# Two graph layers on one core: adjacency loads by quarters, group rows loaded from another queue, one activation table set, and a new order of the attention tiles

## The diff under test

SP loads each row tile by four transfers of 2048 columns (1 MB) instead of one of 8192; PE waits for all four. SP also issues `load_rows` for the groups, behind the row tiles 15, 22, 40 and 56, and POOL no longer does. ACT loads one table set, which has the logarithm, the exponential and the copies, at its start; before, each logarithm and each exponential behind another function had a load ahead of it (147 in all). `l_sum` has a column for each of 4 tiles, so exponents wait for the closing of tile q-4 rather than q-2, and DVE's wait for the exponents of tile q-2 goes. In a step DVE makes the scores of the step's tiles ahead of closing those of the step before. ACT loads a tile's record one step ahead, not two. `STEP` and `BEHIND` have new numbers: q0 at step 19 (18 before), q31 at 61 (64), q47 at 70 (78), q62, the last, at 81 (90); from q31 to q46 two tiles stand in most steps.

```diff
--- before.py
+++ after.py
@@ -57,6 +57,9 @@
 HUB_KEEP = 400
 GSTEP = 32
 BUFS = 4
+CHUNKS = 4
+
+LOADS = [15, 22, 40, 56]
 RECORDS = 8
 RESULTS = 8
 
@@ -103,12 +106,12 @@
 
 
 
-STEP = [18, 19, 20, 20, 21, 21, 22, 22, 23, 23, 24, 24, 25, 25, 26, 26, 39, 43, 45, 47, 48, 50, 52, 53, 54, 56,
...
-BEHIND = [5, 6, 8, 8, 10, 10, 12, 12, 16, 16, 16, 16, 16, 16, 16, 16, 20, 21, 23, 24, 25, 26, 27, 28, 29, 30, 31,
...
+STEP = [19, 19, 20, 20, 21, 21, 22, 22, 23, 23, 24, 24, 25, 25, 26, 26, 39, 43, 45, 46, 47, 48, 49, 50, 51, 52,
...
+BEHIND = [6, 6, 8, 9, 11, 11, 13, 13, 16, 16, 16, 16, 16, 16, 16, 16, 20, 21, 23, 24, 25, 26, 27, 28, 29, 31, 31,
...
 LAST = STEP[-1] + 2
 AT_STEP = {n: [q for q in range(NR) if STEP[q] == n] for n in range(-3, LAST + 1)}
 SCATTER_BEHIND = {n: [q for q in range(NR) if BEHIND[q] == n] for n in range(NR)}
@@ -288,7 +291,7 @@
         prob = [sb(f"prob{i}", [P, 49]) for i in range(2)]
...
-        l_sum = [sb(f"l_sum{i}", [P, 1]) for i in range(2)]
+        l_sum = sb("l_sum", [P, BATCH])
...
@@ -378,20 +381,41 @@
 
         @block.sync
         def _(sp):
-            sp.dma_start(a_buf[:, 0, :], adj[STREAM[0] * P:(STREAM[0] + 1) * P, :]).then_inc(s_a[0], 16)
+            def load_tile(n):
+                for c in range(CHUNKS):
+                    cols = slice(c * (N // CHUNKS), (c + 1) * (N // CHUNKS))
+                    sp.dma_start(a_buf[:, n % 2, cols], adj[STREAM[n] * P:(STREAM[n] + 1) * P, cols]).then_inc(
+                        s_a[n % 2], 16)
+
+            def load_rows(g):
+                a, n, _ = GROUPS[g]
+                if g == 0:
+                    sp.wait_ge(s_constants, 1)
+                    for i in range(2):
+                        sp.wait_ge(s_tab[i], 16 * (BATCHES // 2))
+                elif g >= 2:
+                    sp.wait_ge(s_rec, 16 * sum(m for _, m, _ in GROUPS[:g - 1]))
+                sp.dma_start(rec[g][:, :, 0:D], x[a * P:(a + n) * P, :].rearrange(
+                    "(t p) c -> p t c", p=P)).then_inc(s_recin, 16)
+                sp.dma_start(rec[g][:, :, D:LISTS], h_table[a * P + 1:(a + n) * P + 1, :].rearrange(
+                    "(t p) c -> p t c", p=P)).then_inc(s_recin, 16)
+
+            load_tile(0)
...
+            load_tile(1)
...
             for n in range(2, T):
                 sp.wait_ge(s_packed, n - 1)
-                sp.dma_start(a_buf[:, n % 2, :], adj[STREAM[n] * P:(STREAM[n] + 1) * P, :]).then_inc(s_a[n % 2], 16)
+                load_tile(n)
+                if n in LOADS:
+                    load_rows(LOADS.index(n))
...
@@ -532,21 +556,10 @@
...
-            def load_rows(g):
-                a, n, _ = GROUPS[g]
-                pool.dma_start(rec[g][:, :, 0:D], x[a * P:(a + n) * P, :].rearrange(
-                    "(t p) c -> p t c", p=P)).then_inc(s_recin, 16)
-                pool.dma_start(rec[g][:, :, D:LISTS], h_table[a * P + 1:(a + n) * P + 1, :].rearrange(
-                    "(t p) c -> p t c", p=P)).then_inc(s_recin, 16)
-
             for b in range(BATCHES):
                 pool.wait_ge(s_row, b + 1)
                 pool.dma_start(h_table[b * BATCH * P + 1:(b + 1) * BATCH * P + 1, :].rearrange(
                     "(u p) c -> p u c", p=P), stage[b % 2][:]).then_inc(s_tab[b % 2], 16)
-            for i in range(2):
-                pool.wait_ge(s_tab[i], 16 * (BATCHES // 2))
-            pool.wait_ge(s_constants, 1)
-            load_rows(0)
             pool.wait_ge(s_neutral, 1)
             pool.dma_start(h_table[0:1, :], neutral[0:1, :]).then_inc(s_tabn, 16)
             pool.wait_ge(s_tabn, 16)
@@ -558,8 +571,6 @@
                 for i in range(n):
                     pool.indirect_dma_start(records[g], bass.IndirectOffsetOnAxis(rank[:, g, i:i + 1], 0),
                                             rec[g][:, i, :], None).then_inc(s_rec, 16)
-                if g < 3:
-                    load_rows(g + 1)
                 pool.wait_ge(s_rec, 16 * sum(m for _, m, _ in GROUPS[:g + 1]))
                 pool.dma_start(srec[g][:], records[g][:, LISTS:].rearrange("(t p) c -> p t c", p=P)).then_inc(
                     s_srec, 16)
@@ -727,10 +738,10 @@
             def exponents(q):
                 k = A_SLOTS[q] + 1
                 act.wait_ge(s_e, q + 1)
-                if q >= 2:
-                    act.wait_ge(s_att, q - 1)
+                if q >= BATCH:
+                    act.wait_ge(s_att, q - BATCH + 1)
                 act.activation(prob[q % 2][:, 0:k], e_sc[q % 2][:, 0:k], ACT.Exp, bias=m_neg[q % 2][:, 0:1],
-                               accum_out=l_sum[q % 2][:, 0:1]).then_inc(s_p, 1)
+                               accum_out=l_sum[:, q % BATCH:q % BATCH + 1]).then_inc(s_p, 1)
 
             def tile_normalize(q):
                 c = q % BATCH
@@ -789,6 +800,7 @@
                 act.wait_ge(s_hstep[l], t * 8 + 7)
                 act.activation(hub_y[:], psV[0][:, D:2 * D], ACT.Copy, scale=hub_rstd[:, 0:1]).then_inc(s_hstep[l], 1)
 
+            act.preload_act_table_set("natural_log_exp_and_others")
             copy_words(0)
             for n in range(LAST + 1):
                 if n + 1 in DENSE_STEP:
@@ -814,7 +826,7 @@
                 if n == 13:
                     act.wait_ge(s_rT, 1)
                     act.activation(r_colT[:], psH[0][0:T, 0:P], ACT.Copy).then_inc(s_rTsb, 1)
-                for q in AT_STEP[n + 2] if n + 2 <= LAST else []:
+                for q in AT_STEP[n + 1] if n < LAST else []:
                     load_record(q)
                 for q in AT_STEP[n]:
                     exponents(q)
@@ -867,7 +879,7 @@
             def pack(n):
                 if n >= 2:
                     pe.wait_ge(s_drained, n - 1)
-                pe.wait_ge(s_a[n % 2], 16 * (n // 2 + 1))
+                pe.wait_ge(s_a[n % 2], 16 * CHUNKS * (n // 2 + 1))
                 for h in range(2):
                     rows = a_half[:, n % 2, h * 4 * WORDS:(h + 1) * 4 * WORDS, 1].rearrange(
                         "p (g k n) -> p g k n", k=PLANES, n=P)
@@ -1255,8 +1267,6 @@
                 if i == 0:
                     dve.wait_ge(s_srec, 16 * (g + 1))
                     dve.tensor_tensor(flags[:, T + q:T + q + n], srec[g][:, :, LEN], slot_no[:, q:q + n], ALU.is_gt)
-                if q >= 2:
-                    dve.wait_ge(s_p, q - 1)
                 dve.wait_ge(s_rows[q % BUFS], A_COUNT[q])
                 dve.tensor_scalar(e_raw[:, 0:k], ring[:, at:at + k, D], s, None, ALU.add)
                 dve.tensor_scalar(e_raw[:, k:k + 1], srec[g][:, i, RS:RS + 1], s, None, ALU.add)
@@ -1290,7 +1300,7 @@
                 c = q % BATCH
                 row = trec[:, q % RECORDS, 0:D]
                 dve.wait_ge(s_summed, q + 1)
-                dve.reciprocal(l_inv[:], l_sum[q % 2][:])
+                dve.reciprocal(l_inv[:], l_sum[:, c:c + 1])
                 dve.drain()
                 dve.scalar_tensor_tensor(row, psH[q % 2][:, 0:D], l_inv[:, 0:1], row, ALU.mult, ALU.add)
                 dve.drain()
@@ -1305,7 +1315,7 @@
                 if c == 0:
                     if l == 0:
                         dve.wait_ge(s_hin[0], 32)
-                        dve.wait_ge(s_a[1], 16 * (T // 2))
+                        dve.wait_ge(s_a[1], 16 * CHUNKS * (T // 2))
                     else:
                         dve.wait_ge(s_hin[1], (t + 1) * 48)
                 r = a_buf[:, 0, c * WORDS:(c + 1) * WORDS]
@@ -1376,10 +1386,10 @@
                     mean_row()
                 if n in (15, 30, 46, 62):
                     classify((15, 30, 46, 62).index(n))
+                for q in AT_STEP[n]:
+                    scores(q)
                 for q in AT_STEP[n - 1]:
                     close(q)
-                for q in AT_STEP[n]:
-                    scores(q)
                 for q in AT_STEP[n]:
                     scale_rows(q)
                 if HUB_SCORES <= n < HUB_SCORES + PLANES:
```

More of the change, by code:

```diff
@@ L101 @@
 C_COUNT = [a + b for a, b in zip(gather_counts(C_SLOTS), C_BASE * NC)]
-STEP = [18, 19, 20, 20, 21, 21, 22, 22, 23, 23, 24, 24, 25, 25, 26, 26, 39, 43, 45, 47, 48, 50, 52, 53, 54, 56,
-    57, 58, 59, 60, 61, 64, 65, 66, 67, 68, 69, 70, 71, 72, 73, 74, 75, 75, 76, 76, 77, 78, 79, 80, 81, 82,
-    83, 84, 85, 86, 87, 87, 88, 88, 89, 89, 90]
-BEHIND = [5, 6, 8, 8, 10, 10, 12, 12, 16, 16, 16, 16, 16, 16, 16, 16, 20, 21, 23, 24, 25, 26, 27, 28, 29, 30, 31,
-    32, 33, 34, 35, 36, 37, 38, 39, 40, 41, 42, 43, 44, 45, 46, 48, 48, 50, 50, 51, 52, 53, 54, 55, 56, 57,
-    58, 59, 60, 62, 62, 62, 62, 62, 62, 62]
+STEP = [19, 19, 20, 20, 21, 21, 22, 22, 23, 23, 24, 24, 25, 25, 26, 26, 39, 43, 45, 46, 47, 48, 49, 50, 51, 52,
+    52, 53, 54, 54, 55, 61, 62, 62, 63, 63, 64, 64, 65, 65, 66, 66, 67, 67, 68, 68, 69, 70, 71, 72, 73, 74,
+    75, 76, 77, 78, 78, 79, 79, 80, 80, 81, 81]
+BEHIND = [6, 6, 8, 9, 11, 11, 13, 13, 16, 16, 16, 16, 16, 16, 16, 16, 20, 21, 23, 24, 25, 26, 27, 28, 29, 31, 31,
```

(4 more changed lines are left out.)

## The computation

```
h  = relu(layernorm(x))
# layer 0: attention over the neighbours
H  = h @ W.T + b;  s = H @ a_s;  r = H @ a_r
e  = leaky_relu(A*s + A*r.T, 0.2);  masked = where(A > 0, e, -9e15)
x  = x + softmax(masked, axis=1) @ H
# layer 1: sum over the neighbours, then maximum over the neighbours
h  = relu(layernorm(x)) @ weight
p  = relu(adj @ h + bias)
x  = x + max over the neighbours of p
```

## Baseline

| | |
|---|---|
| median of 3 runs | 2808.73 us (2805.97 to 2810.51) |
| the profiled execution | 2808.39 us, span 2806.3 us |
| mean granted TensorE clock | 0.672 |
| busy over the span: PE / DVE / ACT / POOL | 1009.6 / 1558.6 / 442.1 / 1603.2 us |
| transfers | 450.34 MB, mean 160 GB/s |

### One profiled run, no edit

The page is one execution under the profiler, slowest core; times in us unless marked ns, Lnnn a source line. Parts: engine busy times, 40 slices in busy tenths (PEclk is TensorE's granted clock), DMA queues, the critical chain, the costliest instruction groups (busy, mean ns, idle before and its releaser), DMA issues.

```text
span 2806.3 us, 20029 instructions
## 1 busy us (share of the span) xinstructions
PE 1009.6 (36%) x4702; PEld 591.0 (21%) x4772; DVE 1558.6 (56%) x4160; ACT 442.1 (16%) x880; POOL 1603.2 (57%) x1628
## 2 busy tenths in 40 slices
PE   3663244445044755334356999920000000000000
PEld 1441133311023333233342444410000000000000
DVE  6888688888165867452545555526656671002212
ACT  2741023410000213243461000000000000000000
POOL 0012665020557774775756557457776777667776
PEclk8887677777566887558657999965555555555555
DMA  9999776569567999324523232152242212223221
GB/s 356 368 378 398 217 247 234 193 283 407 168 167 290 385 372 355 62 69 120 137 62 82 60 78 67 52 123 52 67 62 51 53 52 53 49 48 54 53 52 46
DMA packets 121039, 450.34 MB, mean 160 GB/s; under 512 B 31666, under 2 KB 69636, under 8 KB 112596
## 3 DMA queue, kind: packets, MB, share of 16 engines
q1 hardware_dynamic: 42676, 304.96, 27.8%
q0 software_dynamic: 55488, 123.23, 19.8%
q10 hardware_dynamic: 22752, 20.82, 2.4%
HBM read 409.76 MB, written 39.12 MB: 160 GB/s over the span
## 4 chain that ended last, share of the span: by engine, by line
POOL 37%; issue 18%; PE 14%; DVE 14%; DMA 8%; DVEq 5%; another core or an unknown queue 2%; ACT 2%; ACTq 0%; SPq 0%; POOLq 0%
POOL ring L647 22%; PE psV L1046 12%; POOL ring L575 10%; DMA ring<-h_table,srec 2%; POOL records L559 2%; POOL out L653 2%; DMA h_table<-neutral 2%; DVE words L1172 2%; DVEq L1171 1%; DVE ring L1277 1%; PE psH L931 1%; DMA a_buf<-in_adj 1%; DVE words L1163 1%; DVE words L1167 1%
## 5 line engine op out<-in xcount | busy, mean ns | idle before, releaser
L575 POOL DMA_INDIRECT ring<-h_table,srec x523 | 538.7, 1030 | 274.6 <-issue 156.6
L647 POOL DMA_INDIRECT ring<-p_table,srec x554 | 537.2, 970 | 188.8 <-issue 167.7
L1284 DVE TENSOR_TENSOR ring<-ring 128x128 f32<-128x128 f32 (+6 forms) x302 | 147.3, 488 | 561.4 <-DMA ring<-p_table,srec 407.1
L931 PE MATMUL psH<-ring,ident 128*128 128x128 f32 x1046 | 198.4, 368 | 441.8 <-DVEq L1279 441.8
L875 PE MATMUL psV<-a_buf,bit_ident 128*128 128x512 bf16 x1024 | 296.0, 450 | 106.7 <-DMA a_buf<-in_adj 74.0
L931 PEld LDWEIGHTS psH<-ring,ident 128*128 128x128 f32 x1046 | 186.9, 277 | 457.8 <-issue 457.7
L1046 PE MATMUL psV<-rec_all,a_buf 128*128 128x512 bf16 x987 | 221.7, 379 | 1.2
L1056 PE MATMUL psH<-ones_row,flag_col 128*1 128x1 f32 x2 | 0.2, 164 | 588.6 <-DVEq L1513 588.6
L610 POOL DMA_INDIRECT ring<-y_table,srec x177 | 174.4, 985 | 56.0 <-issue 55.7
L875 PEld LDWEIGHTS psV<-a_buf,bit_ident 128*128 128x128 bf16 x1024 | 109.9, 110 | 276.0 <-issue 134.0
L559 POOL DMA_INDIRECT records<-rec_all,rank x63 | 61.9, 983 | 171.1 <-DVEq L1249 108.3
(11 more groups left out here) (234 smaller groups left out, 2219.2 us busy)
## 6 DMA issues: line engine op xcount, KB each, us to landing
a_buf<-in_adj SPq DMA_DIRECT2D x64, 4096.0 KB, 17.0
ring<-p_table,srec POOLq DMA_INDIRECT x554
ring<-h_table,srec POOLq DMA_INDIRECT x523
packed<-wbuf ACTq DMA_DIRECT2D x32, 256.0 KB, 13.1
a_buf<-packed SPq DMA_DIRECT2D x8, 1024.0 KB, 7.1
trec<-records ACTq DMA_DIRECT2D x63, 128.5 KB, 2.8
h_table<-stage POOLq DMA_DIRECT2D x16, 258.0 KB, 11.4
a_buf<-r_row SPq DMA_DIRECT2D x1, 4096.0 KB, 18.7
```

Source lines behind the costliest of these rows:

```text
L575: pool.indirect_dma_start(ring[:, A_AT[q] + j, :], None, h_table, bass.IndirectOffsetOnAxis(srec_u[g][:, i, LIST + j:LIST + j + 1], 0)).th ...
L647: pool.indirect_dma_start(ring[:, C_AT[n] + j, 0:D], None, p_table, bass.IndirectOffsetOnAxis(slot, 0)).then_inc(s_rows[n % BUFS], 16)
L931: pe.matmul(psH[q % 2][:, 0:D], ident[:], ring[:, A_AT[q] + j, 0:D], start=(j == 0), stop=False)
L1284: dve.tensor_tensor(ring[:, at:at + h, 0:D], ring[:, at:at + h, 0:D], ring[:, at + n - h:at + n, 0:D], op)
```

## Forecast, written ahead of the run

The prediction took DVE to set the stream's pace up to q16 and POOL, closest to full, to be the limit behind it. Its terms summed to 139.2 us off 2808.7, giving 2670 us, range 2645 to 2730.

## On the chip

The kernel now needs 3.8% less time.

The changed kernel takes 2699.8 us (median of 8 runs, 2695.2 to 2701.8) against 2807.4 of the kernel before on the same chip: a ratio of 0.9615 (0.9599 to 0.963). It is 108 us faster. The forecast was 2670, with a range of 2645 to 2730: the sign and the range held, and 31 of the 139 us of the sum did not come. The profiled execution has a span of 2702.4 us, 103.9 less than before.

What follows compares the result with a forecast made beforehand.

Steps and rivals of the forecast that it cites:

- landing stays slow: Rival, chance 0.16: the second group's record scatters still land in 40.7 us; 82 us gained, 2727 us.
- q16's scores: DVE's scoring of the second group's first tile: 75.6 of 78.6 us of wait go, 94.8 us gained there.
- Quarters in a row: Rival, chance 0.03: a queue begins a transfer only when the last has landed; 18.9 us a tile, 2834 us.
- Start and second group's ranks: Two table loads (2.6 us) and DVE's first-tile wait (16.6) go; ranks at 589.6 us instead of 608.8.
- q16's sum: PE's sum of q16's slots, which q17's ring slots need: 22.3 us behind q16's scores, unchanged.
- q17 to q30: Tiles behind q16 in the stream, POOL the limit: 250 us become 246, total gain 98.8.
- The way to q31: From q30's last gather to q31's first: 58.3 us become 32.2, 26.1 gained (0 to 27).
- Third group: The group from q31, 95 gathers and 16 scatters on POOL: 162 us become 155, total gain 131.9.
- the way to q47: Change from third to fourth group: 36.5 us become about 30, total gain 138.4.
- fourth group: Its 82 gathers took 136 us; the dense tile's part on ACT and PE adds 3 (0 to 20).
- close steps wait: Rival, chance 0.14: two tiles a step make POOL's 48.0 us of waits for y rows grow by half; 2694 us.
- End: From the last gather to the last y scatter's issue: 30.8 us become 27, total gain 139.2.

Runs made afterwards that it cites:

- quarters alone: The kernel before with each adjacency tile loaded as four DMAs of a quarter of the columns, nothing else changed: 2727.7 us.
- the kernel with the old plan: The changed kernel with the steps and scatter places (STEP, BEHIND) of the kernel before, 92 steps instead of 83: 2687.1 us.
- the kernel with the sum first: The changed kernel with PE's sum of q16's slots in step 40 put ahead of the packing of row tile 41: 2688.4 us.
- the kernel with the rows later: The changed kernel with the third group's rows loaded behind row tile 43 instead of 40: 2693.2 us.

## Review

### Why the prediction was right, and where it was not

**The direction and the mechanism** held. The prediction's main step, that POOL's packets are late because they wait for SP's of 29 KB, is shown from both sides: quarters alone give 79 us, whole loads in the changed kernel cost 39. The price was off. Between the forecast and the rival "landing stays slow" lie 57 us; the kernel with whole loads, which has that state, measures 2738.7, only 39 above the changed kernel. It is 41 us later at q16's scores, where 31 had been worked out, and gets 12 back at once, as its q16 is summed 21.9 us behind its scores. And where the rival kept 25.6 us of wait ahead of the third group, it has 12.6.

As the Trainium skill has it (DMA: Bandwidth & Descriptors, Queues, rings and completion order), each engine goes round its queues packet by packet; the nearly equal counts with whole loads, 700 and 620, agree. With quarters, 1106 to 2313, nothing can be told of it, as POOL's queue does not always hold a packet.

"Quarters in a row" fell: between 50 and 600 us DVE never waited over 2 us, so the row tiles kept its pace. But one of the signs named for being wrong came true in part: the quarters of row tile 40 were issued by 663.2 and PE could start on them at 698.99, over 35 us later, while q16's gathers ran. It was PE's sum that paid for it, not DVE's extraction. The Trainium skill (DMA: Bandwidth & Descriptors, Bandwidth) wants at least 1 MiB a transfer for 75% of the peak. A quarter is just 1 MiB, and four of them queued behind each other cost little: 16.87 MB in 50 us against 18.22 for whole loads, with 0.7 MB more of POOL's beside them, so 3% less in all.

**Start and second group's ranks**: 588.2 against 589.6. Right in the number. The 16.6 us of it were put down to the step that q0 moved; rows that land sooner take that wait away without it, as the kernel with the old plan shows.

**q16's scores**: 700.5 against 694.8. The records' wait was 6.2 where 3 was taken, the lists' 10.6 where 7.5 was, and the last gathered rows took 16.4 us from issue to use (684.1 to 700.5) where 12 were taken. The check named ahead, no wait over 5 us ahead of step 39, held; the waits of L575 for the records were 7.8, 6.2, 7.6 and 1.9 in the four groups, so three of them not below 6.

**The step that failed is q16's sum, taken as unchanged at 22.3 us behind its scores.** It took 33.9. The prediction listed 2 MB of rows behind tile 40 as 5 us of the stream's time, and did not ask what PE has ahead of q16's sum. With the wait for rows gone, the packing of tile 41 was late next: 11.4 us of the missing 31, shown by the kernel with the sum first. The rows behind tile 40 are part of that lateness (6.6 us by the kernel with the rows later), the slow engines beside q16's gathers, told of below, stand beside them. It is the very question the prediction put at each removed wait, what is late next, left out at this one.

**q17 to q30**: 248.2 us against 246, right. **The way to q31** took 37.9 against 32.2: the landing was 7.6 instead of 4. **Third group** 149.5 against 155, **the way to q47** 31.9 against 30, **fourth group** 137.7 against 138.5. The last is right by two errors that cancel: the dense tile was priced at 3 us with bounds of 0 to 20, and the group costs 12.7 more than with the old plan, where that tile stands in the third; the table loads, priced at nothing with bounds of 0 to 41, are worth 10 there. The rival "close steps wait" named these places. POOL's waits for y rows fell from 48.0 to 37.4 us and did not grow by half, but 37.4 is above the 30 us that had been named as a sign of being wrong. Ahead of the last gather they fell from 25.1 to 9.4 us; behind it they rose from 22.8 to 28.0.

**End**: 35.2 us from the last gather to the end of the last scatter, against 27, with the last scatter issued at 1374 and not near 1346. Two steps and a table pair were taken off; that the four splits of step 79 and the four of step 81, 11.1 and 10.7 us, had come to stand there was in the diff only through a constant that it left alone. With the old plan this way is 19.3 us. And the prediction took the plan as a gain of 12 and more in several terms; as a whole it is a loss of 12.7.

**Summed up**: 5.7 us late at q16, 11.6 at its sum, 2.2 in the second group, 5.7 to q31, minus 5.5, plus 1.9, minus 0.8, and 8.2 at the end are 29 of the 31 to 35 missing. The rest is within what single profiled runs differ by: from the first dense matmul to the end it is 1304.0 us before and 1308.6 after, 1306.9 with the old plan and 1305.1 with the sum first.

What stays open is why the fourth group's gathers are 6.4 us longer with the new plan (4.4 of them went when the dense tile's scores left the group), and the cause of the slow gathers told of below.

### What to carry to other kernels

When a change removes a wait of 80 us, go through what stands ahead of the next dependent instruction on every engine, in program order, and ask of each when its own input lands: here one packing of 5 us, waiting for a load, took back 12. After a change of plan, look at every step number that was fixed by hand: what used to lie in the middle of the last group lay at its end. And cut large transfers of a queue that shares the engines with small urgent ones before moving anything else; it was 79 us of the 108 with a few lines.

### What the runs showed of the hardware that I had not expected

A DMA issue can block its engine for long: the `h_table` load of SP at 664.15 took 35.72 us to issue (row above), where the median of the quarters' issues is 0.43 and the longest of them 20.39. The quarters of tile 41 came behind it, at 699.92. What holds such an issue up no run here separates.

Full DMA engines need not move much. In the 20 us from 680 the queues show the tail of q16's gathers beside the adjacency:

```profile
DMA packets 960, 2.54 MB, mean 127 GB/s; under 512 B 273, under 2 KB 273, under 8 KB 856
q0 software_dynamic: 482, 0.99, 66.8%
q1 hardware_dynamic: 478, 1.55, 25.4%
```

482 packets of POOL's queue take 66.8% of 320 engine-us, 0.44 us each. In the 10 us from 655 on, 276 of them took 15.3% of 160, 0.09 us each, and the rate was 396 GB/s. By the kernel the empty slots of a list all point at one row of the table, and q16's last columns should hold many of these; that many reads of one row are what is slow here was not tried. Eight y scatters of the same queue fall into that stretch as well.

A gather's instruction on POOL gets longer beside wide instructions of DVE. In the fourth group of the changed kernel:

```profile
1228.67 0.94 POOL L586 DMA_INDIRECT ring<-h_table,srec  x1 [0.30 <-issue]
1229.92 3.05 POOL L586 DMA_INDIRECT ring<-h_table,srec  x1 [0.30 <-issue]
1233.27 1.69 POOL L586 DMA_INDIRECT ring<-h_table,srec  x1 [0.30 <-issue]
```

while DVE ran the scaling of 1920 columns from 1229.6 and a plane of the dense tile behind it:

```profile
1232.09 0.75 DVE L1324 TENSOR_SCALAR V<-a_buf,rs_col 128x1024 f32<-128x1024 f32 x1
```

0.94 us became 1.7 to 3.1. Over the fourth group's 82 gathers the mean is 1062 ns, with the old plan 984. No run here separates the two instructions' shares.
